# Experts inside the attention loop on the score banks, local layers alone in the second chain, a written order for each engine

## The edit

- The experts leave the second chain. Each period's 21 expert pieces (norm transpose and router, 16 gate and value steps, 4 projections) are spread over 51 of the 96 pairs and run inside the attention loop on banks SC and SC+1. Gate and value matmuls of a step are issued together, after the product of the step before; tanh, gating and product use one tile in place.
- The second chain has the two local layers alone, each cut into an attention and a FFN part. The local norm reads whole rows from PSUM: an identity matmul puts the unshifted half beside the shifted one (4 matmuls more; 4 statistics and 4 normalising instructions in place of 8 each). A residual sum moves to GpSimd (`base`).
- Three sets of norm statistics instead of two; some tiles share memory in other ways.
- The steady loop runs over b = 0 to 4 with the stages D, C, A; the parts before and after it are cut anew.
- `side_by_side` goes by a written string for each engine, in which each letter takes the next piece of one part. Pieces are cut finer on VectorE: every wait of an instruction for the one before it is now a place where other parts may be put. Gap-filling `yield`s are gone.

```diff
-            for _, i, _ in sorted(order):
-                next(stages[i][0])
+            for c in turns:
+                next(runs[PARTS.index(c)])
...
+            def spread(b, *ranges):
+                places = [(i, p) for i, (p0, p1) in enumerate(ranges) for p in range(p0, p1)]
+                steps = [("h", b, 0)] + [x for e in range(NE) for x in [("s", b, 4 * e + j) for j in range(4)] + [("e", b, e)]]
+                tables = [{} for _ in ranges]
+                for k, x in enumerate(steps):
+                    i, p = places[k * (len(places) - 1) // (len(steps) - 1)]
+                    tables[i][p] = x
+                return tables
...
-            def period(b):
-                A, C_, D_, D1 = (b + 2, "A"), (b, "C"), (b, "D"), (b - 1, "D")
-                side_by_side(*stage(0, C_, D1, A, None, (D1, "ctx", 3)), *stage(32, A, C_, D_, None, (C_, "ctx", 3)),
-                             *stage(64, D_, A, (b + 1, "C"), None, (A, "ctx", 3)),
-                             experts(b - 1, *SPANS["experts"]), local(b + 1, 1, *SPANS["local1"]), local(b + 2, 0, *SPANS["local0"]))
...
+            with eng.Fori(0, B - 3) as b:
+                D_, C_, A, D1 = (b, "D"), (b + 1, "C"), (b + 3, "A"), (b + 1, "D")
+                more = spread(b, (9, 31), (0, 29))
+                side_by_side(turns[3], *stage(D_, (b + 2, "A"), C_, None, ((b + 2, "A"), "ctx", 3), None, (b + 1, 1)),
+                             *stage(C_, D_, A, None, (D_, "ctx", 3), more[0]),
+                             *stage(A, C_, D1, None, (C_, "ctx", 3), more[1]),
+                             *experts(b), part("base", b + 2, C_), *layers(b + 2, b + 1))
...
+            last = spread(b + 2, (0, 21))[0]
+            side_by_side(turns[5], part("steps", [last[p] for p in sorted(last)]), *experts(b + 2))
```

On TensorE, the piece inside the loop, and the expert step as it was and as it is:

```diff
             def loop(...):
...
+                        if free:
+                            pe.wait_ge(*free)
+                            free = None
                         score_masks(X, m)
...
+                    if more and p in more:
+                        if free:
+                            pe.wait_ge(*free)
+                        elif X:
+                            pe.wait_ge(*on(X, "mx", m + 1))
+                        else:
+                            pe.wait_ge(*on(S, "mx", PAIRS))
+                        free = yield from expert(more[p])
...
-                    if n:
-                        pe.wait_ge(*at("M", "gate", b, n))
-                    if j == 0 and e:
-                        pe.wait_ge(*at("M", "acc", b, e))
-                    nc.tensor.matmul(bank(LO), e_wv[:, e, j * P:(j + 1) * P], hT[1],
-                                     start=True, stop=True).then_inc(sem("M", "g_ps"), 1)
-                    yield
-                    if n:
-                        pe.wait_ge(*at("M", "act", b, n))
...
-                    nc.tensor.matmul(bank(LO + 1), e_wv[:, e, FF + j * P:FF + (j + 1) * P], hT[1],
-                                     start=True, stop=True).then_inc(sem("M", "v_ps"), 1)
...
+                if kind == "s":
+                    e, j = n // 4, n % 4
+                    nc.tensor.matmul(bank(SC), e_wv[:, e, j * P:(j + 1) * P], hTM,
+                                     start=True, stop=True).then_inc(sem("M", "g_ps"), 1)
+                    nc.tensor.matmul(bank(SC + 1), e_wv[:, e, FF + j * P:FF + (j + 1) * P], hTM,
+                                     start=True, stop=True).then_inc(sem("M", "v_ps"), 1)
+                    yield
+                    return at("M", "act", b, n + 1)
```

VectorE's side of the step:

```diff
+                elif kind == "s":
+                    dve.wait_ge(*at("M", "tanh", b, n + 1))
+                    nc.vector.scalar_tensor_tensor(eact[:, n % 4, :], eact[:, n % 4, :], 1.0, bank(SC), ALU.add,
+                                                   ALU.mult).then_inc(sem("M", "gate"), 1)
+                    yield
+                    dve.wait_ge(*at("M", "v_ps", b, n + 1))
+                    dve.wait_ge(*at("M", "gate", b, n + 1))
+                    nc.vector.tensor_tensor(eact[:, n % 4, :], bank(SC + 1), eact[:, n % 4, :],
+                                            ALU.mult).then_inc(sem("M", "act"), 1)
```

More of the change, by code:

```diff
@@ L142, in network_kernel @@
[L142 to L148, removed]
+        l_c = sb("l_c", [P, NT, 2 * LH, LD])
+        l_T = sb("l_T", [P, 8, L])
+        ssum = sb("ssum", [P, NT, 2 * LH])
+        nm = sb("nm", [P, NT, WIN])
+        nmT = sb("nmT", [WIN, L], fp32r)
@@ new lines, in network_kernel @@
+        l_rd = sb("l_rd", [P, 2, 2, NT])
+        l_o = l_c[:, 0:2, :, :].rearrange("p a h d -> p (a h d)").rearrange("p (t n) -> p t n", t=NT)
+        l_p = l_c[:, 2:4, :, :].rearrange("p a h d -> p (a h d)").rearrange("p (x n) -> p x n", n=L)
+        l_oT, hidT, gel = l_T[:, 0:4], l_T[:, 0:3], l_T[:, 4:7]
+        l_s = [l_T[:, w * LP:(w + 1) * LP, L - P:L].rearrange("p n (x d) -> p n x d", d=LD) for w in range(2)]
+        sq = [l_v2[:, 1 + k, :, :].rearrange("p h e -> p (h e)")[:, 0:L] for k in range(2)]
@@ new lines, in network_kernel @@
+        hn1 = l_p[:, 0, :].rearrange("p (t c) -> p t c", t=NT)
+        hT1 = l_p[:, 1, :]
+        hn = [work[:, 1, 0:NT * C].rearrange("p (t c) -> p t c", t=NT), hn1]
+        hT = [work[:, 1, NT * C:2 * NT * C], hT1]
+        eact = sb("eact", [P, FF // P, L])
+        lg = sb("lg", [P, NT, NE])
+        lmax = sb("lmax", [P, NT])
+        free = sb("free", [P, NT])
+        pick = sb("pick", [P, NT, NE])
+        hnM = eact[:, 0, :].rearrange("p (t c) -> p t c", t=NT)
+        hTM = yo[:, :, :].rearrange("p t c -> p (t c)")
@@ L236, in network_kernel, with side_by_side @@
                  + [("Q", NT - 1), ("K", NT - 1)])
[L238 to L247, removed]
-            for _, i, _ in sorted(order):
-                next(stages[i][0])
-            for g, *_ in stages:
-                assert next(g, None) is None
+        def side_by_side(turns, *runs):
+            for c in turns:
+                next(runs[PARTS.index(c)])
+            for run in runs:
+                assert next(run, None) is None
@@ L253, in on, with batch_loop, part, stage @@
         def on(S, what, n):
             return at(S[1], what, S[0], n)
[L257 to L280, removed]
+        def batch_loop(eng, turns, parts):
+            def part(name, *links):
+                return parts[name](*links) if name in parts else iter(())
+            def spread(b, *ranges):
[6 more added lines that the diff above has]
+                return tables
+            def stage(S, prv, nxt, old, after, more=None, base=None):
+                runs = [part("loop", S, nxt, prv, old, more)]
@@ L297, in stage @@
                     after = (nxt, "kq", 6)
-                runs.append(part("pg", t + 28, t + 29, S, 2, prv or old, after))
+                runs.append(part("pg", S, 2, prv or old, after))
                 if not nxt:
-                    runs += [part("tail", t + STEP_N, t + STEP_N + 1, S),
-                             part("pf", t + STEP_N + 1, t + STEP_N + 4.5, S, (S, "ctx", 3))]
-                return runs
[L304 to L308, removed]
@@ L335, in batch_loop @@
[L335 to L343, removed]
@@ L344, in batch_loop, with alone @@
[L344 to L347, removed]
+                    runs += [part("tail", S), part("pf", S, (S, "ctx", 3), base)]
+                return runs
+            def alone(S, old, after):
+                return [part("pa", S, old, after), part("kq", S, 0, 4, old, (S, "qkv", 4)),
+                        part("kq", S, 4, 6, old, (S, "kq", 4)), part("kq", S, 6, 8, old, (S, "kq", 6)), part("lead", S, old)]
@@ new lines, in layers, with experts @@
+            def layers(b, prv):
+                return [part("local", b, 0, prv), part("ffn", b, 0), part("local", b, 1, None), part("ffn", b, 1)]
+            def experts(b):
+                return [part("mstart", b), part("picks", b), part("mend", b)]
+            A0, A1, C0 = (0, "A"), (1, "A"), (0, "C")
+            side_by_side(turns[0], *alone(A0, None, None), *stage(A0, None, None, None, (A0, "kq", 8)))
+            eng.wait_ge(loaded, 16 * n_loads["rest"])
+            side_by_side(turns[1], *alone(A1, A0, (A0, "res", 1)),
+                         *stage(A1, None, None, A0, (A1, "kq", 8), None, (0, 1)), part("base", 0, None), *layers(0, None))
@@ new lines, in batch_loop @@
+            b = B - 3
+            D_, C_, D1, C2, D2 = (b, "D"), (b + 1, "C"), (b + 1, "D"), (b + 2, "C"), (b + 2, "D")
+            m5, m6 = spread(b, (9, 31), (0, 29)), spread(b + 1, (9, 31), (0, 29))
+            side_by_side(turns[4], *stage(D_, (b + 2, "A"), C_, None, ((b + 2, "A"), "ctx", 3), None, (b + 1, 1)),
+                         *stage(C_, D_, None, None, (D_, "ctx", 3), m5[0]),
+                         *alone(D1, C_, (C_, "res", 1)), *stage(D1, None, C2, C_, (D1, "kq", 8), m5[1]),
+                         *stage(C2, D1, None, None, (D1, "ctx", 3), m6[0]),
```

(127 more changed lines are left out.)

558 lines of the change are left out of this document (248 added, 310 removed).

## The program it belongs to

```python
x = _layernorm(x + _L0_attn_ref(x, ...))   # A: causal attention, 16 heads of 8, rope
x = _layernorm(x + _L0_ffn_ref(x, ...))    # two local layers: windowed attention (8 heads of 64) and gated FFN
x = _layernorm(x + _L1_attn_ref(x, ...))   # C: full attention, 16 heads of 8
x = _layernorm(x + _L1_ffn_ref(x, ...))    # D: norm, conv, causal attention; then M:
# M, mixture of experts, all four experts computed for all rows, one picked by argmax of the router
for e in range(E):
    gv = h @ expert_wv[e]                      # 128 -> 2*512
    gate_raw, value = jnp.split(gv, 2, axis=-1)
    y = gate_raw * jax.nn.sigmoid(gate_raw) * value @ expert_proj[e]
    out = out + jnp.where((expert_idx == e)[..., None], y, 0.0)
```

## Where the time went without the edit

| | |
|---|---|
| time, median of 3 (lowest to highest) | 3546.85 us (3544.28 to 3549.64) |
| profiled execution, its own time | 3540.2 us |
| its span | 3538.4 us |
| PE busy | 2791.4 us, 79% |
| DVE busy | 1869.2 us, 53% |
| ACT busy | 1376.0 us, 39% |
| POOL busy | 542.6 us, 15% |
| granted TensorE clock, mean | 0.86 of full speed |

### Profiler output for the unedited kernel

The page is one execution under the profiler, slowest core; times in us unless marked ns, Lnnn a source line. Parts: engine busy times, 40 slices in busy tenths (PEclk is TensorE's granted clock), DMA queues, the critical chain, the costliest instruction groups (busy, mean ns, idle before and its releaser), DMA issues.

```text
span 3538.4 us, 55032 instructions
## 1 busy us (share of the span) xinstructions
PE 2791.4 (79%) x21184; PEld 1510.9 (43%) x21184; DVE 1869.2 (53%) x3772; ACT 1376.0 (39%) x2062; POOL 542.6 (15%) x338
## 2 busy tenths in 40 slices
PE   4777678878878878788887878788887888687876
PEld 2344343444445434444344444445344443352433
DVE  3354446455664556564664655555664644545524
ACT  1334325444434434343443434443443443234321
POOL 0123303030030301230030300321020300300000
PEclk9789879889989889898999889998899889776858
DMA  3000000000000000000000000000000000000000
GB/s 107 4 12 12 14 1 12 1 14 1 1 15 4 12 1 4 12 15 2 1 15 1 15 2 3 13 4 12 1 4 12 12 1 1 14 1 1 4 1 4
DMA packets 24095, 32.03 MB, mean 9 GB/s; under 512 B 6243, under 2 KB 20493, under 8 KB 22797
## 3 DMA queue, kind: packets, MB, share of 16 engines
q1 hardware_dynamic: 23820, 28.30, 3.2%
HBM read 11.28 MB, written 2.10 MB: 4 GB/s over the span
## 4 chain that ended last, share of the span: by engine, by line
issue 54%; PE 22%; POOL 10%; DVE 9%; ACT 3%; SPq 0%; POOLq 0%; DMA 0%; DVEq 0%; ACTq 0%
POOL rn L1070 4%; POOL l_c L1067 3%; PE ps L568 3%; PE ps L554 3%; DVE stack L1233 3%; POOL l_c L1073 2%; ACT prob L915 1%; POOL rstd L1043 1%; PE ps L504 1%; PE ps L781 1%; PE ps L546 1%; PE ps L816 1%; PE ps L519 1%; PE ps L527 1%; PE ps L711 1%
## 5 line engine op out<-in xcount | busy, mean ns | idle before, releaser
L1233 DVE TENSOR_REDUCE stack<-ps 128x2 fp32r<-128x1024 f32 (+3 forms) x768 | 735.2, 957 | 839.2 <-PE ps L527 819.9
L915 ACT ACTIVATE prob<-ps 128x1024 f32<-128x1024 f32 (+3 forms) x768 | 622.1, 810 | 875.9 <-PE ps L554 871.3
L1043 POOL TENSOR_TENSOR rstd<-mv,m_half 128x4 f32<-128x4 f32 x64 | 64.4, 1007 | 2749.6 <-DVE mv L1143 2749.1
L554 PE MATMUL ps<-QM,KT 32*128 32x512 f32 (+3 forms) x1536 | 382.9, 494 | 56.8 <-DVE stack L1233 37.7
L527 PE MATMUL ps<-KT,QT 24*128 24x512 f32 (+3 forms) x1536 | 387.5, 501 | 0.0
L554 PEld LDWEIGHTS ps<-QM,KT 32*128 32x128 f32 x1536 | 160.8, 205 | 238.9 <-issue 150.2
L665 PE MATMUL ps<-lw_qkv,xsT 128*128 128x512 f32 x384 | 228.8, 689 | 30.8 <-DVE l_T L1313 19.0
L546 PE MATMUL ps<-mask_h,ident_h 128*128 128x128 bf16 x1024 | 159.3, 243 | 72.3 <-ACT prob L915 53.5
L519 PE MATMUL ps<-mask_h,ident_h 128*128 128x128 bf16 x1024 | 159.4, 243 | 57.4 <-DVE stack L1233 55.2
L1067 POOL TENSOR_TENSOR l_c<-l_c,l_T 128x512 f32<-128x512 f32 x128 | 164.2, 1288 | 230.9 <-DVE l_T L1313 230.6
L1070 POOL TENSOR_TENSOR rn<-ssum,m_half 128x16 f32<-128x16 f32 x64 | 190.3, 2973 | 5.8
(11 more groups left out here) (179 smaller groups left out, 4494.6 us busy)
## 6 DMA issues: line engine op xcount, KB each, us to landing
l_v<-l_v SPq DMA_DIRECT2D x16, 520.0 KB, 4.6
l_v<-l_v SPq DMA_DIRECT2D x16, 390.0 KB, 6.0
xin<-in_L_attn_x_dram SPq DMA_DIRECT2D x8, 256.0 KB, 2.8
e_wv<-in_L_ffn_expert_wv_dram SPq DMA_DIRECT2D x1, 2048.0 KB
out_dram<-yo SPq DMA_DIRECT2D x8, 256.0 KB, 2.3
lw_qkv<-in_L_ffn_wqkv_dram SPq DMA_DIRECT2D x1, 1536.0 KB
e_pr<-n_L_ffn_expert_proj_dram SPq DMA_DIRECT2D x4, 256.0 KB
lw<-in_L_ffn_w_dram SPq DMA_DIRECT2D x1, 682.0 KB
```

The source lines that it names most:

```text
L554: nc.tensor.matmul(ps[:, SK + x, 0:L - q0], KT[r:r + SLOT, g, j * P:(j + 1) * P], QM[r:r + SLOT, g % 2, q0:L], start=(s == "C"), stop=True ...
L915: nc.scalar.activation(prob[:, slot(n):slot(n) + 2, q0:L], ps[:, SK:SK + 2, 0:L - q0], ACT.Exp, scale=float(HD) ** -0.5).then_inc(sem(s, " ...
L1233: nc.vector.tensor_reduce(stack[:, 0, i, h:h + 2, MSLOT], ps[:, SC:SC + 2, 0:N], X, ALU.max, negate=True).then_inc(sem(s, "mx"), 1)
```

## A guess before measuring

The prediction took TensorE's in-order queue to bound the kernel: 3547 us, less 135 in five loop periods, less 20 at the edges, plus 11 for the last expert tail, about 3403; it kept 3415 us, range 3270 to 3560.

## On the chip

Faster: a run takes 10.3% less time than it did.

The kernel takes 3177.34 us (median of 4 runs, 3161.31 to 3198.45) against 3545.57 us: ratio 0.8966, 95% interval 0.8911 to 0.9022. The forecast was 3415 us with a range from 3270 us: the direction was right, the gain of 368 us is almost three times the 132 us forecast, and the time lies outside the range.

The account below looks back on a forecast made before the run.

Parts of the forecast that it names:

- TensorE's in-order queue is the limit: Steady loop: TensorE binds, waiting 78 us a period; 25 to 30 us of it back in each of five periods, about 135 us.
- TensorE's work is nearly unchanged: Steady loop: TensorE's work, about 362 us a period, stays nearly the same; no time was entered for it in the sum.
- The length of a period: Steady loop: one batch's period takes some 440 us, with about 362 us of TensorE work and 78 us of waiting.
- the experts' serial stretch in the second chain: Second chain: the change removes about 110 us per period of serial expert steps, leaving two local layers, some 330 us.
- The end: Last batch's expert tail, 80 us: a step of 2.5 us becomes 3.2 us, plus 11 us.
- The edges: Outside the five loop periods: 20 us saved.
- The way to the other side: TensorE waits for products behind VectorE's reductions: 1.5 us at 21 insertions in eight batches, 250 us; about 3640 us; slower 0.19.

Follow-up runs that it names:

- the altered kernel: Changed kernel with 16 pieces of other parts moved ahead of 9 of 16 expert steps in TensorE's steady-loop order; 3272.64 us, ratio to before 0.9238.

## Looking back

### Why the prediction had the direction and missed the size

**The main cause.** The kernel is 368 us faster (3545.57 to 3177.34 us, ratio 0.8966) because the written order puts other ready work behind much of what TensorE would wait for, once the experts run inside the attention loop; TensorE is idle for 33.0 us less a period, and with that went a higher mean granted clock, 0.89 to 0.97, and 32.7 us less of busy time. With the order alone undone in the steady loop, and all else of the change kept, the kernel took 3509.7 us, and a period of the loop 406.2 us: before it was 406.1, after 340.7. With 16 pieces of TensorE's order moved from behind nine expert steps to before them, it took 3272.64 us, 17.7 us more per period. That is the direct evidence for the mechanism, and it covers 27% of the 65 us. The rest of the order, and the share that each engine's order has, were tested only all at once. The order is needed for the gain. That it is enough without the new place of the experts was not shown.

**That TensorE's in-order queue is the limit, with waits of which about a third would come back.** The prediction took TensorE as the engine that binds, with 78 us of waiting a period. Right in kind, and nearly in size: the forecast was 25 to 30 us less waiting per period, and idle time fell by 33.0 us (74.5 to 41.5).

**That TensorE's work is nearly unchanged.** This is the step that failed: the prediction took the busy time as fixed and had no term for it in its sum. The number of matmuls is the same, but their time isn't: 331.8 us a period before, 299.2 us after, since the mean granted clock rose from 0.89 to 0.97, between the levels of 1.2 and 2.4 GHz. The term was set to zero and measured 32.7 us a period, 163 us in five, which is most of the 236 us between the forecast gain and the measured one. The rows for it were there: experts beside the loop ran at 0.95, local layers at 0.88, the end at 0.91, so busy time read at such clocks was no fixed amount of work. Why the clock rose as far as it did stays open, since no run changed it by itself. The Trainium skill says that activity releases the throttle (TensorE: Matmul & The Clock Gate, "What's actually happening"). The two kernels agree in direction.

**The length of a period.** It was taken as 440 us, two windows of 110 and 330 us put end to end; it was 406. The 362 us of work were 30 us more than the 331.8 us of a real period, since the two windows together are longer than one; the idle time of 78 us was near the measured 74.5.

**That the experts' serial stretch in the second chain was what had to go.** The prediction let the change take 110 us a period of serial steps off that chain. Their going is not enough: with the experts on the score banks but the order by common places, the loop is as slow as before. Under that order the move is worth 14 us a period (420.2 to 406.2 us, the first figure from one run). The experts cost 25.5 us a period inside the loop, and 21.6 us in a stretch of their own: in both places this is less than the busy time that went with them (36.8 and 29.3 us a period), so they fill gaps in part. Whether they had to go wasn't settled. The kernel that put them back into a stretch of their own took 3545.21 us, 413.0 us a period, so all of the gain was lost; but there the local layers were also pressed into 59 of 96 pairs, and with the experts left out it still took 391 us a period. Either that order is poor, or such pressing is the price of the stretch.

**The end.** The last batch's experts, with nothing beside them, were forecast 11 us longer, at 3.2 us a step in place of 2.5: the end took 92 us in place of 80, at 3.33 us a step. Right.

**The edges.** The rest of what lies outside the five periods was forecast 20 us shorter. The trace has it 51 us shorter: 69 us less ahead of the first residual sum of stage D, and 17 us more between the sixth and the eighth. No run took this apart.

**The way to the other side.** A wait of TensorE for a product at each insertion, 1.5 us each, was priced at 250 us. The wait is real: 1.24 us was seen where only a short pair of masks stood behind the step. The written order hides most of it; three periods of the kernel after have 6.7 us of it at the next scores' masks. The mechanism was right, and the forecast gave it no more than a chance of 0.19 without looking at the strings, which tell it before any run: 2.4 pieces of other parts between a step and the next scores, against 0.9 by the old rule.

**VectorE's finer cuts.** The prediction had no term for the places at VectorE's own waits. With most of them undone the kernel took 3239.53 us: 62 us of the 368.

### What to carry to other kernels

Where several chains share an in-order engine that is busy for 80% of the time, look at what its program has between a matmul and the next instruction that needs that matmul's result back from another engine, and put ready work of another chain there, enough to last as long as the detour (3.33 us for matmul, tanh and two VectorE operations here). Chains merged by evenly spread places leave this to chance. When you price idle time on TensorE, read the granted clock in the same row and add what the busy time would lose at a higher clock: here that was as much as the idle time that came back. When an experiment needs a new order, run it once more with the disputed work left out, to see whether the order or the work is slow. It tells these two apart, and not whether a better order exists.

### What the runs showed of the hardware that was not expected

The granted clock can be low although TensorE seems busy and never waits long. In the kernel whose experts are left out of a stretch of their own, TensorE was busy for 46.75 of 60 us with next to nothing but the attention loop, the longest of its waits for another engine was 1.4 us, and the clock was 0.59. With local layers beside the loop it was busy for 76.49 of 100 us, about the same share, and the clock was 0.90. The two shares are less alike than they look, as busy time is itself stretched by a low clock: busy time times clock, an estimate of the same work at full clock, is some 28 of 60 us (46%) against 69 of 100 us (69%). Which of the two, less work or another mix of it, made the difference was not tried; the loop's score and key matmuls have 24 and 32 rows, most of those of the local layers 64 and 128. The kernel without experts whose loop ran alone for a stretch had 0.84 over three periods, the changed kernel without experts 0.94, with nearly the same number of matmuls (7339 and 7336) in 391 and 315 us a period.

In-order execution showed as the Trainium skill has it (TensorE: Matmul & The Clock Gate, "The mechanism": matmuls keep program order at start and end): in the step shown of the altered kernel, TensorE stood 1.24 us at the masks of the next scores, and the matmuls behind them in its order began only after them.
